# A gated expert layer: experts' units taken batch by batch instead of expert by expert

### Which function is being tuned?

```python
def _L0_ffn_ref(x, gate_w, Wu, Wv, Wo):        # E, R, K = 8, 128, 2
    logits = jnp.einsum('bnd,de->bne', x, gate_w)
    topv, topi = jax.lax.top_k(logits, K)
    w = jax.nn.softmax(topv, axis=-1)
    u = jnp.einsum('bnd,edr->bner', x, Wu)
    v = jnp.einsum('bnd,edr->bner', x, Wv)
    s = jax.nn.silu(u) * v
    Y = jnp.einsum('bner,erd->bned', s, Wo)
    y_sel = jnp.take_along_axis(Y, topi[..., None], axis=2)
    return jnp.einsum('bnkd,bnk->bnd', y_sel, w)
x = x + _L0_ffn_ref(_layernorm(x, axis=-1), ...)
```

### Which lines change?

A unit's number i is now read as batch first and expert second: units 0 to 7 are experts 0 to 7 with the first batch, units 8 to 15 the same with the second. Before, units 2e and 2e + 1 were expert e with either batch. What follows from it in the diff: expert k is needed at unit k instead of unit 2k; VectorE makes the low parts of expert 4 to 7 in its loop steps 3 to 6 (before: in steps 3, 5, 7 and 9), and ScalarE the high parts in its steps 2 to 5 (before: 2, 4, 6 and 8). TensorE's opening has units 0 and 1 of the first batch around the second batch's transposes, with both halves of unit 0 before them, and `expert_in(1, 1)` before the transposes of the logits instead of after them. The first batch's output tiles may be stored after unit 7, and consecutive units add to the same four tiles of `resid`.

```diff
@@ output stores (SyncE)
-                sp.wait_ge(s["ffn_added"], (E - 1) * TT + t + 1)
+                sp.wait_ge(s["ffn_added"], (t // LT * E + E - 1) * LT + t % LT + 1)
@@ ScalarE's loop, for i in range(2, E * B):
                 sigmoid(i)
                 products_high(i - 1)
-                if i % 2 == 0 and 4 + (i - 2) // 2 < E:
-                    expert_high(4 + (i - 2) // 2)
+                if i + 2 < E:
+                    expert_high(i + 2)
@@ add_experts (VectorE)
-                e, b = divmod(i, B)
+                b, e = divmod(i, E)
...
-                        dve.wait_ge(s["ffn_added"], k - B * LT + 1)
+                        dve.wait_ge(s["ffn_added"], k - LT + 1)
@@ VectorE's loop
             for i in range(1, E * B):
-                if i % 2 == 1 and 3 <= (i + 5) // 2 < E:
-                    split_expert((i + 5) // 2)
+                if i == 1:
+                    split_expert(3)
+                elif 3 <= i < E - 1:
+                    split_expert(i + 1)
                 expert_products(i)
                 if i == E * B - 1:
                     add_experts(i - 2)
@@ the order of TensorE's opening
             expert_in(0, 0)
+            expert_in(0, 1)
 
             pe.wait_ge(s["logit_rows_copied"], 1)
             transpose_tokens(2, 1)
-            expert_in(0, 1)
+            expert_in(1, 0)
             tokens_split(2, 1)
             logits(1)
-            expert_in(1, 0)
+            expert_in(1, 1)
             transpose_logits()
-            expert_in(1, 1)
             for i in range(2, E * B):
                 if i < E * B - 1:
                     expert_out(i - 2)
```

### Where does the old version spend its time?

The page is one execution under the profiler, slowest core; times in us unless marked ns, Lnnn a source line. Parts: engine busy times, 40 slices in busy tenths (PEclk is TensorE's granted clock), DMA queues, the critical chain, the costliest instruction groups (busy, mean ns, idle before and its releaser), DMA issues.

```text
span 1504.8 us, 43018 instructions
## 1 busy us (share of the span) xinstructions
PE 1474.4 (98%) x19458; PEld 997.1 (66%) x19458; DVE 1337.0 (89%) x1073; ACT 1141.4 (76%) x1356; POOL 51.4 (3%) x52
## 2 busy tenths in 40 slices
PE   8999899999999999999999999999999989989998
PEld 6676466666666666666666666666666678877787
DVE  3857999999999999999999999999999985576666
ACT  3455699999999999999999999999999943134211
POOL 1010400000000000000000000000000030000000
PEclk9999899999999999999999999999999999999999
DMA  9848230000000000003000000000000020130001
GB/s 356 291 138 240 46 94 2 3 2 2 2 2 2 2 3 2 2 2 106 2 2 2 2 2 2 2 2 2 2 3 2 3 105 1 55 114 0 0 1 56
DMA packets 39052, 62.53 MB, mean 42 GB/s; under 512 B 3346, under 2 KB 14674, under 8 KB 38482
## 3 DMA queue, kind: packets, MB, share of 16 engines
q1 hardware_dynamic: 38868, 59.76, 12.3%
HBM read 51.27 MB, written 2.10 MB: 35 GB/s over the span
## 4 chain that ended last, share of the span: by engine, by line
PE 88%; DVE 9%; ACT 2%; issue 1%; DMA 1%; DVEq 0%; SPq 0%; ACTq 0%
PE psum L1656 29%; PE psum L1705 28%; PE psum L1451 12%; PE psum L1674 7%; PE psum L1479 3%; PE psum L1492 3%; DVE arena L1177 3%; DVE late_parts L927 1%; PE psum L1866 1%; PE psum L1868 1%; PE psum L1867 1%; ACT arena L697 1%; DMA arena<-in_ctx_dram 1%; DVE bn L893 0%; DVE arena L1314 0%
## 5 line engine op out<-in xcount | busy, mean ns | idle before, releaser
L1177 DVE TENSOR_TENSOR arena<-arena 128x2048 bf16<-128x2048 f32 (+1 forms) x456 | 1010.2, 2288 | 9.2 <-ACT arena L697 9.0
L697 ACT ACTIVATE arena<-psum 128x1024 f32<-128x1024 f32 x1024 | 961.0, 1033 | 60.2 <-PE psum L1656 60.0
L1705 PEld LDWEIGHTS psum<-arena 128*128 128x128 bf16 x14560 | 566.3, 98 | 218.0 <-DVE arena L1177 4.2
L1656 PE MATMUL psum<-arena 98*128 98x512 f16 x2048 | 614.0, 381 | 4.8 <-ACT arena L697 3.1
L1705 PE MATMUL psum<-arena 128*128 128x65 f16 x14560 | 593.9, 194 | 0.6 <-DVE arena L1177 0.6
L1451 PE MATMUL psum<-late_parts 128*128 128x512 f32 x864 | 205.7, 394 | 7.1 <-DVE resid L1239 3.7
L1656 PEld LDWEIGHTS psum<-arena 98*128 98x128 f16 x2048 | 130.7, 98 | 108.2 <-ACT arena L697 102.1
L1451 PEld LDWEIGHTS psum<-late_parts 128*128 128x128 f32 x864 | 161.8, 189 | 42.2 <-DVE late_parts L1227 3.9
L1674 PE MATMUL psum<-arena,resid 128*33 128x512 f32 x448 | 118.8, 609 | 0.0
L943 DVE COPY arena<-psum 128x1024 f32<-128x1024 f32 x32 | 39.1, 1223 | 54.6 <-PE psum L1479 54.4
L863 ACT ACTIVATE arena<-psum 128x512 f32<-128x512 f32 x16 | 9.6, 598 | 89.2 <-PE psum L1451 89.2
(11 more groups left out here) (190 smaller groups left out, 694.1 us busy)
## 6 DMA issues: line engine op xcount, KB each, us to landing
arena<-in_ctx_dram SPq DMA_DIRECT2D x32, 1024.0 KB, 7.5
arena<-in_L_attn_w_qkv_dram SPq DMA_DIRECT2D x3, 1024.0 KB, 9.5
resid<-in_x_dram SPq DMA_DIRECT2D x4, 512.0 KB, 9.4
arena<-arena SPq DMA_DIRECT2D x8, 256.0 KB, 4.5
arena<-in_L_ffn_Wu_dram SPq DMA_DIRECT2D x8, 256.0 KB, 4.3
arena<-in_L_ffn_Wv_dram SPq DMA_DIRECT2D x8, 256.0 KB, 4.8
arena<-in_L_ffn_Wo_dram SPq DMA_DIRECT2D x2, 1024.0 KB, 9.1
out_dram<-resid SPq DMA_DIRECT2D x8, 256.0 KB, 2.2
```

The lines of the kernel that those rows point to most:

```text
L697: nc.scalar.activation(place_of(g), psum[:, sl:sl + 2, :].rearrange("p a n -> p (a n)"), ACT.Exp, scale=SCALE).then_inc(s["exp_done"], 1)
L1177: nc.vector.tensor_tensor(prob_lo[:, first - 1:first - 1 + size].rearrange("p a n -> p (a n)"), both, hi, ALU.subtract).then_inc(s["lo_rea ...
L1656: last = nc.tensor.matmul(psum[:, 2 * (g % 2) + a, :], kparts[0:3 * DH + 2, first:first + P], qparts[0:3 * DH + 2, b * H + h, :], start=Tr ...
L1705: mm = nc.tensor.matmul(psum[:, 4 + n % 2, t * OC:(t + 1) * OC], lhs, v, start=first and a == 0 and t == 0 and part == 0, stop=False, skip ...
```

### What were the times without the change?

| what | value |
|---|---|
| time, median of 3 runs | 1508.13 us |
| profiled execution: its own time | 1507.43 us |
| profiled execution: span | 1504.8 us |
| TensorE matmul busy (PE) | 1474.4 us, 98% of the span |
| VectorE busy (DVE) | 1337.0 us, 89% |
| ScalarE busy (ACT) | 1141.4 us, 76% |
| share of PE in the chain that ended last | 88%; DVE 9% |
| mean granted TensorE clock | 0.994 of full speed |
| `add_experts`, 64 instructions | 43.5 us busy, 744 ns each |

### What happened to the run time?

Change in run time: +0.45%.

The changed kernel takes 1515.12 us (median of 6 runs, 1514.79 to 1516.94) against 1508.09 us before (6 runs, 1507.56 to 1508.34): a ratio of 1.0045, 95% interval 1.0035 to 1.0056. It is 7.0 us slower; 5.1 us were forecast, and the range ended at 1514.5 us.

A forecast was written before the change was run, and what follows sets the result against it. TensorE was taken to bound the expert layer: 1508.1 + 0.9 (opening, net) + 4.4 (split waits) - 0.2 (early stores) = 1513.2 us, 8 times in 10 between 1511.4 and 1514.5 us.

The forecast's parts named there:

- The waits for the splits: In the loop, units 4 to 7 each wait 1.1 us for VectorE's split of their expert: 4.4 us lost.
- The half unit that left its place before the second expert output product: In the opening, expert_in(1, 1) no longer fills the time before expert_out(1), so TensorE idles about 2.6 us.
- The two waits gained back: In the opening, waits before the second batch's token transposes (1.13 us) and logits (0.60 us) are covered: 1.7 us gained.
- No term for the clock: Before expert_out(1), about 2.6 us of TensorE idle time was counted, with nothing added for a slower clock.
- The early stores: At the kernel's end, storing the first batch early may save 0.2 us.

The follow-up runs named there:

- second profile: The changed kernel run again with no edit, for another profile and more times: 1514.79 us (4 runs), ratio 1.0050 to the kernel before.

### Why was the prediction right in its mechanisms and wrong in its time?

The time rose by 7.0 us, 1508.09 to 1515.12 us, where a rise of 5.1 us to 1513.2 us and at most to 1514.5 us had been forecast. The main cause is that the eight experts are now needed twice as fast, one per unit instead of one per two, while VectorE splits their weights only one step ahead: TensorE waits for the split of experts 4 to 7, and the starts of those units stand 9.4 to 9.5 us apart instead of 8.37. (A unit is one expert with one batch; a split makes the low parts of an expert's weights, which TensorE needs for that unit.) With those splits moved one loop step ahead and nothing else altered, the starts stand 8.4 us apart and the kernel takes 1511.10 us, 4.0 us less. The rest is TensorE's opening: with its old order put back alone the kernel takes 1512.89 us. With both put back, and the experts still in the order of batches, it takes 1508.14 us, ratio to the kernel before 1.0000 (0.9991 to 1.0010).

Point by point:

- **The waits for the splits, forecast 4 x 1.1 = 4.4 us: right.** From the start of unit 3 to that of unit 8 the second profile of the changed kernel takes 46.17 us and the kernel before 41.83, which is 4.3 us more. The chain was the one forecast: VectorE's four adds, then the split of 1.89 us, then the next unit.
- **The half unit that left its place before the second expert output product, forecast 2.6 us of loss: right.** That product comes 12.0 us after the logits' transposes in both kernels, because it waits for the end of a long chain on VectorE, and TensorE had a half unit to do meanwhile. Moving that half unit in the kernel before, and nothing else, made the stretch up to that product 2.7 us longer and the kernel 1510.82 us (1508.47 us beside it without the edit).
- **The two waits gained back, forecast 1.7 us: too large.** The step added the idle times of the weight loads (1.13 and 0.60 us). The matmuls themselves show only 0.71 and 0.17 us of idle time there. Neither is the gain: between starts, the same work took 0.9 us more in the kernel before up to the token transposes and 0.4 us more up to the logits. Measured to the logits' transposes, the changed kernel has 2.70 us more work behind it and comes 18.30 - 16.90 = 1.40 us later after the first batch's logit matmuls, so the gain was 1.3 us. The opening lost 1.4 us net, not 0.9.
- **No term for the clock: this step failed.** The prediction counted an idle time of 2.6 us before the second expert output product as idle time alone and put the matmuls behind it at full rate. In both profiles of the changed kernel the granted clock falls behind it (0.66 over the 5 us from 1390 to 1395 us in the first) and matmuls of 512 columns stand 0.43 us apart instead of 0.23. From that product to the start of unit 4 the kernel before takes 2.58 + 8.37 = 10.95 us. The changed kernel takes 3.61 + 10.16 = 13.77 us, of which 1.1 us are the wait for the split: 1.7 us are the clock's. The second profile gives 4.18 + 9.54 - 10.95 - 1.1 = 1.7 us as well. Against the kernel with the old opening put back, which has the same wait for the split and no fall, it is 1.6 us in either.
- **The early stores, forecast 0.2 us of gain: 0.1 us.** From the start of unit 8 to the end it is 73.57 us before and 73.4 to 73.5 us changed.

In the layer, 1.4 + 1.7 + 4.3 - 0.1 = 7.3 us, against 154.18 - 146.86 = 7.3 us in the profiles and 7.0 us in the medians. With 1.7 us for the clock the forecast's sum would have been 1514.9 us; the 0.4 us too much on the two waits is the other, smaller error.

How sure the clock's part is: it fell in three of the four profiles with at least 2.4 us of idle time there, in none of the four with 0.6 us or less. The one exception is the kernel before with the half unit moved, whose layer grew by 2.9 us alone. An idle time of 2.35 us at 163 us, which all eight profiles have and no edit touches, has a fall behind it in five of them. So idle time of this length makes the fall possible and does not force it. How often it comes in the executions of which no trace was kept, and so how much of the median's 7.0 us it makes, is not settled: their mean granted clock is on record, but it holds the falls ahead of the layer too. Putting the old opening back took 2.2 us off the median with the splits late and 3.0 us with the splits ahead, where its idle time alone accounts for 1.4.

### What carries over to other kernels?

When a loop order is turned round, count for each operand prepared on the way how many steps lie between its making and its use, before and after: arithmetic that is equal in sum can still come due twice as fast, and the fix was one step of lead, on engines that had room. Filler work is worth most where another engine's long chain must be covered; here the half unit taken from behind the logits' transposes lost 2.7 us, and having the others one half unit further ahead gained 1.3. And a forecast idle time on TensorE like the 2.4 us here should carry a term for the clock behind it, 1.6 to 1.7 us in these profiles, with the chance that it doesn't come.

### What did the runs show of the hardware?

- After 8.5 us of unbroken matmuls, 2.42 to 2.45 us of idle time were followed by a fall to the lower clock in three profiles and by none in a fourth. The fall did not come at once: the doubled distance began 0.9, 1.1 or 1.5 us after TensorE had resumed (1389.09 after 1388.22, 1391.63 after 1390.55, 1390.36 after 1388.88), so matmuls at full rate came in between, and each fall cost 1.6 to 1.7 us.
- Elsewhere in the eight profiles, 1.8 us of idle time at 1330 us had a fall behind it in one, 2.35 us at 163 us in five, and 3.7 us at 1231 us in all eight. The same eight matmuls of 512 columns at 163 us took 3.56 us with a fall and 2.01 us without. So executions of one kernel differ by such steps without any edit.
- At 1.2 and 2.4 GHz the matmuls of 512 columns stood 0.43 and 0.23 us apart. The Trainium skill, "TensorE: Matmul & The Clock Gate" (Wait — 56ns, not 53.3ns?), gives 426.7 ns and 215.7 ns; the first agrees, the second is somewhat under this kernel's distance.
- Four gated adds on VectorE that go to the same tiles as the four before them cost nothing here: 8.37 us between units with either order.
- Idle time of 0.78 us in TensorE's row (the bracket) went with 1.1 us more between the starts of two units, 0.71 us with 0.9 us and 0.17 us with 0.4 us: a matmul's row, 0.39 us, reaches past the start of the next, 0.23 us later.
